# A vision-tower kernel: ScalarE takes tile 3's exponential ahead of its sines, GpSimd's bias and mean additions of a tile wait for its gates

## What was changed

In the written-out start, ScalarE takes the exponential of tile 3 directly after the copy of turnp's high part, ahead of the six sines and of the copy of the gated values. On GpSimd, for every tile, the bias is now added first and the mean subtracted second; the bias addition waits for the tile's gates (hw_ready), and for tiles 1 to 12 the subtraction also waits until VectorE has finished its small v factors of the tile three ahead (v_chain). The result waits for the last of the two operations, which is now the subtraction.

```diff
--- before.py
+++ after.py
@@ -902,9 +902,9 @@
             act.wait_ge(lorb_in, 16)
             act.activation(lb_hi[:, :], lb_raw[:, :], ACT.Copy).then_inc(lorb_hi, 1)
             k_high(2)
+            exponentials(3)
             sines(3)
             gated_high(0)
-            exponentials(3)
             h2_deviation(1, 1)
 
             steps(act, step)
@@ -1021,12 +1021,16 @@
             pool.tensor_tensor(lb_lo[:, :], lb_raw[:, :], lb_hi[:, :].bitcast(F), ALU.subtract).then_inc(lorb_lo, 1)
 
             def add_bias(t, par):
+
                 pool.wait_ge(h2t_ready, t + 1)
                 pool.wait_ge(h2_dev, t + 1)
+                pool.wait_ge(hw_ready, t + 1)
+                pool.tensor_tensor(h2[par][:, :], h2[par][:, :], bias[:, :], ALU.add).then_inc(bias_added, 1)
+                if later(t, 1) and real(t + 3):
+                    pool.wait_ge(v_chain, t * 4 + 15)
+                pool.wait_ge(bias_added, t + 1)
                 pool.tensor_tensor(h2[par][:, :], h2[par][:, :], st2[:, par, 1:2].to_broadcast([P, L]), ALU.subtract)\
                     .then_inc(mean_added, 1)
-                pool.wait_ge(mean_added, t + 1)
-                pool.tensor_tensor(h2[par][:, :], h2[par][:, :], bias[:, :], ALU.add).then_inc(bias_added, 1)
 
             def step(t, par):
                 add_bias(t - 1, 1 - par)
@@ -1298,7 +1302,7 @@
 
             def result(t, par, cols=slice(0, L)):
 
-                dve.wait_ge(bias_added, t + 1)
+                dve.wait_ge(mean_added, t + 1)
                 h = h2[par][:, cols]
                 dve.scalar_tensor_tensor(h, acc_b[:, cols], st2[:, par, 4:5], h, ALU.mult, ALU.add).then_inc(out_ready, 1)
```

## The computation

```python
h = tok(log_dt, Lambda, x, 1024)                   # (16, 128, 1024): sum over 64 states of W * exp(P)
h = h + einsum('bsk,nk->bsn', layernorm(h), weight * mask)
n = layernorm(h)
base_out  = einsum('bsd,od->bso', n, W_base) + b_base
weights   = sparsemax(einsum('bsd,ed->bse', n, W_router) + b_router)   # the gates, 8 experts
hr        = einsum('bsd,edr->bser', n, lora_A)
h = h + base_out + einsum('bser,bse,ero->bso', hr, weights, lora_B)
```

## Baseline

| | us |
|---|---|
| median of 3 runs | 515.29 (515.22 to 520.09) |
| span of the profiled execution | 518.4 |
| TensorE matmul busy | 482.8 (93%) |
| VectorE busy | 407.0 (79%) |
| ScalarE busy | 261.4 (50%) |
| GpSimd busy | 118.0 (23%) |
| TensorE's share of the chain that ended last | 89% |
| GpSimd, mean subtraction (L1026), x16 | 30.4, mean 1.90 |
| GpSimd, bias addition (L1029), x16 | 38.4, mean 2.40 |
| VectorE, result (L1303), x17 | 20.7, mean 1.22 |

### Profiler output for the unedited kernel

The page is one execution under the profiler, slowest core; times in us unless marked ns, Lnnn a source line. Parts: engine busy times, 40 slices in busy tenths (PEclk is TensorE's granted clock), DMA queues, the critical chain, the costliest instruction groups (busy, mean ns, idle before and its releaser), DMA issues.

```text
span 518.4 us, 7462 instructions
## 1 busy us (share of the span) xinstructions
PE 482.8 (93%) x2475; PEld 406.8 (78%) x2475; DVE 407.0 (79%) x860; ACT 261.4 (50%) x478; POOL 118.0 (23%) x107
## 2 busy tenths in 40 slices
PE   2388888989999999999999999999999999999995
PEld 1276776868888888888888888888888888888884
DVE  7999979898888888888888888888888888854241
ACT  3769894846464626363554646462636455232200
POOL 0742885530303020020303030302102030303020
PEclk9999999998999999999999999999999999999998
DMA  8995040120304031212112030403121211212011
GB/s 285 405 324 112 6 146 19 48 85 18 111 0 117 9 91 35 81 46 81 46 40 86 17 110 0 114 12 90 36 82 46 71 52 42 81 32 91 1 40 40
DMA packets 28764, 40.83 MB, mean 79 GB/s; under 512 B 10760, under 2 KB 21192, under 8 KB 28744
## 3 DMA queue, kind: packets, MB, share of 16 engines
q1 hardware_dynamic: 28368, 40.49, 25.7%
q10 hardware_dynamic: 376, 0.10, 0.1%
HBM read 23.80 MB, written 16.78 MB: 78 GB/s over the span
## 4 chain that ended last, share of the span: by engine, by line
PE 89%; ACT 4%; DVE 2%; issue 2%; POOL 1%; DMA 0%; DVEq 0%; ACTq 0%; POOLq 0%
PE acc_b L483 38%; PE acc_a L483 32%; PE turnp L467 6%; PE small L507 4%; PE turnp L476 3%; PE small L509 2%; PE acc_b L403 1%; PE acc_b L447 1%; PE acc_b L423 1%; ACT wa_hi L704 1%; PE xps L457 1%; ACT wb_hi L725 0%; DVE mask_sum L1115 0%; ACT wa_raw L699 0%; ACT x_hi L762 0%
## 5 line engine op out<-in xcount | busy, mean ns | idle before, releaser
L1026 POOL TENSOR_TENSOR h<-h,st 128x1024 f32<-128x1024 f32 x16 | 30.4, 1897 | 330.4 <-PE turnp L476 326.3
L483 PE MATMUL acc_b<-wb_hi,x_hi 128*128 128x512 f32 x256 | 84.0, 404 | 0.1
L483 PE MATMUL acc_a<-wa_hi,x_hi 128*128 128x512 f32 x256 | 82.6, 399 | 1.3 <-issue 0.8
L483 PE MATMUL acc_b<-wb_lo,x_hi 128*128 128x512 f32 x256 | 80.5, 391 | 0.0
L483 PE MATMUL acc_b<-wb_hi,x_lo 128*128 128x512 f32 x256 | 80.5, 391 | 0.0
L483 PE MATMUL acc_a<-wa_hi,x_lo 128*128 128x512 f32 x256 | 80.4, 390 | 0.0
L483 PE MATMUL acc_a<-wa_lo,x_hi 128*128 128x512 f32 x256 | 80.4, 390 | 0.0
L797 ACT ACTIVATE x_hi<-turnp 128x1024 fp32r<-128x1024 f32 x16 | 16.4, 1024 | 79.4 <-PE turnp L476 79.4
L483 PEld LDWEIGHTS acc_b<-wb_lo,x_hi 128*128 128x128 f32 x256 | 48.1, 188 | 10.4
L483 PEld LDWEIGHTS acc_b<-wb_hi,x_lo 128*128 128x128 f32 x256 | 48.1, 188 | 10.4
L483 PEld LDWEIGHTS acc_a<-wa_hi,x_lo 128*128 128x128 f32 x256 | 48.0, 188 | 10.2
(11 more groups left out here) (202 smaller groups left out, 934.0 us busy)
## 6 DMA issues: line engine op xcount, KB each, us to landing
h<-rows_out SPq DMA_DIRECT2D x16, 512.0 KB, 3.2
out<-h SPq DMA_DIRECT2D x15, 512.0 KB
rows_out<-b_sb SPq DMA_DIRECT2D x56, 128.0 KB, 2.3
mask_raw<-in_L_attn_mask SPq DMA_DIRECT2D x8, 512.0 KB, 10.0
wa_raw<-in_L_attn_weight SPq DMA_DIRECT2D x8, 512.0 KB, 10.5
wb_raw<-in_L_ffn_W_base SPq DMA_DIRECT2D x8, 512.0 KB, 14.3
rows_out<-tmp SPq DMA_DIRECT2D x8, 128.0 KB, 2.3
xn<-in_x SPq DMA_DIRECT2D x15, 64.0 KB
```

The costliest lines, as they stand in the source:

```text
L483: return pe.matmul(cols, a, rows, start=first, stop=last)
L1026: pool.tensor_tensor(h2[par][:, :], h2[par][:, :], st2[:, par, 1:2].to_broadcast([P, L]), ALU.subtract)\
```

## Forecast, written ahead of the run

The prediction took TensorE's matmuls to set the pace from step 3, leaving only step 2 to gain: 2.09 us idle plus 1.71 us clock, 3.8 us, so 515.3 - 3.8 = 511.5 us, range 510.4 to 513.7.

## On the chip

The edit hardly moved the run time (-0.39%).

| | before | after |
|---|---|---|
| median, us | 515.38 | 514.47 |
| shortest, us | 515.22 | 513.93 |
| longest, us | 520.67 | 516.70 |
| executions | 22 | 22 |
| ratio after to before, 95% interval | | 0.9961 (0.9944 to 0.9979) |

The kernel is a little faster: 0.9 us by the medians, 1.3 us by the shortest executions, and 2.0 us by the ratio (515.38 x 0.0039), whose interval stays under 1. The two profiles differ by 6.2 us, far more than the times do, because the profile of before is from an execution of a rare kind (its span of 518.4 us belongs to the times of about 520 us, and most executions of the unchanged kernel have a span of about 513.5 us).

The account below looks back on a forecast made before the run.

Parts of the forecast that it names:

- Only the start of the loop counts; from step 3 on TensorE has no gap: From step 3 TensorE's matmuls set the pace, so moved GpSimd or VectorE work within slack gains nothing; only step 2 counts.
- The way to the slower side: GpSimd beside the v factors stretches VectorE past its slack in 13 steps, 0.6 us lost in each, making 519 us.
- GpSimd's moved operations were forecast to end some 2 us before VectorE's result needs them: In later steps GpSimd's operations (1.9 and 2.4 us) move beside k turn, v factors and v table, ending 2 us early.
- v_sb's last addition loses 2.2 us beside GpSimd: In step 2 this VectorE addition takes 3.44 us beside GpSimd's bias addition, against about 1.23 us in step 3.
- The exponential ahead of the sines brings 0.6 us and costs nothing: In step 2 VectorE waits 1.51 us for ScalarE's exponential; putting it first brings some 0.6 us through to v_sb.
- 2.09 us of idle time goes: In step 2 TensorE's 2.09 us wait for tile 3's tables vanishes, since 0.6 + 2.2 = 2.8 us exceeds it.
- And 1.71 us of clock: Behind the gap, first-stage product to first base matmul takes 5.33 us instead of 3.62; without it 1.71 us goes.

## Review

### Why the prediction was right on the place and the sign, and too high on the size

**The main cause.** At the start of the loop, in step 2, GpSimd's bias addition on tile 1 (2.40 us) ran at the same time as VectorE's last addition of tile 3's v table, whose two inputs lie in SBUF as well. That addition took 3.2 to 3.4 us instead of 1.2, the tables of tile 3 came 2.0 to 2.2 us later, and TensorE stood idle for them: 1.44 us in a second profile of the unchanged kernel, which lacks the late load told below. With both additions of tile 1 waiting for that tile's gates, VectorE's addition took 1.22 us and the idle time was gone. Moving tile 1's two additions alone took the kernel from 515.60 to 514.26 us (shortest 515.29 to 513.60), as much as moving those of all tiles (514.25 us).

**"Only the start of the loop counts; from step 3 on TensorE has no gap."** Right. From the first base matmul behind tile 3's product to the end both profiles take 397.4 to 397.5 us. The busy rows of one loop step, 130 to 158 us, before (columns: bounds, length, busy of PE, PEld, DVE, ACT, POOL, clock, DMA share, GB/s):

```profile
130.00:158.00 28.00, 28.00 (x146) 23.76 (x145) 23.21 (x50) 14.29 (x26) 4.29 (x2) 1.00 0.20 60
```

and after:

```profile
130.00:158.00 28.00, 28.00 (x146) 23.79 (x145) 22.66 (x50) 14.78 (x27) 4.31 (x2) 1.00 0.21 59
```

VectorE is busy 0.55 us less in such a step and TensorE exactly as long, so the freed time is worth nothing there. The way to the slower side, GpSimd stretching VectorE past its slack in every step, did not occur. GpSimd's moved operations were forecast to end some 2 us before VectorE's result needs them; those of tile 1 ended 1.7 us before it (126.49 and 128.16 us), those of tile 2 3.8 us (152.05 and 155.83 us).

**"v_sb's last addition loses 2.2 us beside GpSimd."** Right: 3.44 us became 1.22 us. The Trainium skill, SBUF — State Buffer, section "SBUF: two separate sides", says that VectorE and GpSimd share one pair of ports, that a VectorE operation with two SBUF inputs contends for it with a GpSimd operation that reads SBUF, and that the loser is blocked for the whole instruction. The traces agree: GpSimd's addition started at 105.78 us, VectorE's at 105.82, GpSimd's ended at 108.18 and VectorE's at 109.26 us, 1.08 us behind it. The two products before it, which read PSUM as one input, took 1.21 us each in the same trace, though both ran beside GpSimd's subtraction (103.81 to 105.70 us) for most of their time.

**"The exponential ahead of the sines brings 0.6 us and costs nothing."** This step failed. With the exponential alone put first the time stayed where it was (515.66 against 515.77 us, ratio 0.9992, 0.9974 to 1.001). The prediction looked at VectorE's wait for the exponential and not at what stands behind the sines on ScalarE: the copy of the gated high part now ended later, TensorE's wait ahead of the expert products rose from 0.41 to 0.80 us, and VectorE's result of tile 0, ahead of the v table, waits for those very products. The 1.51 us of wait for the exponential was itself large: 0.49 us in the second profile of the unchanged kernel. In profiles without a late load, both parts together took 24.37 us from tile 2's to tile 3's product and GpSimd's part alone 23.99, so the early exponential cost 0.38 us. Where a late load had already held TensorE up for 2.2 us at 83 us, as in the profile that the prediction read, it cost nothing, and some 0.5 us did come through: v_sb's last addition started 15.32 us behind tile 2's product instead of 15.80. But with GpSimd's part in there was no gap left to shorten, and the two products lay as far apart as without it (23.33 against 23.37 us).

**"2.09 us of idle time goes."** The gap was mis-sized for the ordinary case. The profile of before showed it in an execution where a 512 KB load of rows landed after 4.7 us (3.2 to 3.9 us in the four profiles that do not have the wait), VectorE waited for it, and TensorE stood idle 2.27 us at 83 us, before anything that the change touches. Profiled again, the unchanged kernel had no such wait; it stood idle for 1.44 us ahead of tile 3's product, and for 0.41 us ahead of tile 0's expert products. With both parts in it stands idle for 0.80 us ahead of the expert products and not at all ahead of tile 3's product. Net 1.44 + 0.41 - 0.80 = 1.05 us, where the start-to-start interval gives 25.58 - 24.37 = 1.21 us and the shortest executions 1.29 us.

**"And 1.71 us of clock."** This term was taken from the same unusual profile. There the granted clock was 0.53 from 116 to 118 us, in the product behind the gap, so nearly all of it at the lower level, 1.2 of 2.4 GHz. In the second profile of the unchanged kernel it was 1.00 behind a gap of 1.44 us, and product and router took 3.71 us instead of 5.33. So in most executions there was nothing to win back. In the unusual execution both terms were there: from tile 2's product to the first base matmul behind tile 3's it took 25.58 + 5.33 us, and the full change with the same upstream wait 23.33 + 3.63 us, 3.95 us less, close to the 3.8 us of the prediction. Before the change 10 of 68 executions took 519.8 us or more; with GpSimd's additions moved, in any of the forms tried, none of 57 took over 516.7 us. With the exponential alone moved, where the gap was still 0.96 us, the longest of 12 took 517.3 us. That those ten all lose the clock behind the gap was not shown for each; the one that was profiled did. The mean granted clock of six others is on record, 0.990 to 0.994, where most of the unchanged kernel's executions have 0.996 or more, which fits but does not say where it was lost. It would explain why the ratio (2.0 us) says more than the shortest executions (1.3 us).

So the right sum for most executions was about 1.2 us and not 3.8, and the time 514.5 us by the median instead of 511.5. That median lies above the stated range (510.4 to 513.7 us); by the ratio, which also counts the long executions of before, the time is 515.3 x 0.9961 = 513.3 us, inside it.

### What to carry to other kernels

Ask of two engines that contend not how long they work but what the stretched operation holds up: here one VectorE operation stretched by 2 us in the first loop step was worth the whole gain, and the same move in the later steps, where TensorE had no gap, was worth nothing. When an operation is put earlier on an in-order engine, price what then comes later behind it, down to the engine that sets the time. Before a term is read from one profile, compare its span with the times of unprofiled runs: here a span of 518.4 us against a time of 515.3 us said that the profile showed a rare execution, since in every run the time is 1.7 to 1.9 us longer than the span, and one of the three times of before, 520.09 us, was of that kind. The wait for the exponential, the gap and the clock's loss were all larger in it than in the second profile.

### What the runs showed of the hardware that was not expected

The start of this kernel has two courses, and they go with how fast one 512 KB load lands. In four profiles it landed in 3.2 to 3.9 us and TensorE passed 83 us without idle time. In three it took 4.5 to 5.0 us, VectorE waited 1.0 to 1.5 us, its next addition began behind the start of a GpSimd operation, and TensorE lost 2.2 us. With both parts of the change in, 1.0 us of that comes back, since the gated part is then ready in time (23.33 us between the two products against 24.37).

Who waits went by who came first. In the first profile of before VectorE's addition began at 79.49 us, behind the start of GpSimd's operation (78.80 us, 2.39 us), and took 2.77 us. In the second, VectorE's began at 78.69 us while the GpSimd operation before was still running (until 79.19 us) and took 1.59 us; GpSimd's next operation began at 79.28 us, behind it, and took 3.25 us instead of 2.39.

Idle time of TensorE was not always followed by a slower clock: 2.09 us was followed by a granted clock of 0.53, 1.44 us and 0.96 us by 1.00. One profile of each is too little for a rule, and the idle time at 83 us, 2.2 us long, was followed by 1.00 in all three profiles that have it.

A switch of ScalarE's function table cost no more than its load: the gated copy ended at 99.28 us, the table load ran from 99.30 for 1.28 us, and the exponential started at 100.59 us. The Trainium skill, ScalarE: Activation LUTs, section "What ACT_TABLE_LOAD costs", gives about 1.28 us for the load, with which these traces agree, and about as long again for a drain, which they do not show here.
